# A fused graph-attention and state-space kernel: the middle stage reordered, the row copies moved to ScalarE, four lower bounds issued ahead of the next sums

## The chip, the cores and the metric

One Trainium2 chip, all eight of its cores. Each core computes 2 of the 16 batch elements, with no exchange between cores. The time is the device time of the slowest core, in microseconds; the kernel before takes 94.92 us (median of 3 runs, 94.6 to 95.18).

## The reference, cut to what matters

Two layers, each added to its input. The first is four steps of graph attention (the last step's context is combined with the input), the second a small state-space model. The first layer ends in x, from which the second starts.

```python
for t in range(4):                       # layer 1, per batch element, 128 entities, width 128
    xc = x_ctx; pl = lin(x_loc, w_pl); pc = lin(xc, w_pc)
    joint = concat(x_loc, xc, pl * pc)
    q, k, v = lin(joint, w_q), lin(joint, w_k) * pk(t), lin(joint, w_v) * pv(t)
    score = the sum over 4 edge types of where(adj == i, q @ w1 + k @ w2, 0), leaky, masked
    x_ctx = lin(concat(xc, softmax(score) @ v), w_mu)
x = x + lin(concat(x_loc, x_ctx), w_cb)

xr, gate = split(x @ W_in.T)             # layer 2, inner width 256, 16 states
xc = silu(causal_conv4(xr + t_emb) + b)  # depthwise, 4 taps along the 128 positions
xn = layernorm(xc)
Bm, Cm, dt = split(xn @ W_xproj.T)
Ad = 1 - tanh(A_log) * 0.01 * tanh(dt @ W_dt.T + b_dt)
Bd = Bm * min(norm(xn), 1)
h[s] = clip(h[s-1] * Ad[s] + Bd[s] * xn[s], -10, 10)     # 16 x 256 states, 128 positions
y[s] = Cm[s] @ h[s] + D * xn[s]
x = x + (y * silu(gate)) @ W_out.T
```

## The kernel before

It is written by hand, engine by engine: every engine (TensorE as `pe`, VectorE as `v`, ScalarE as `act`, GpSimd as `pool`, SyncE as `sp`) has its own list of instructions in a fixed order, and semaphores tie the lists together. There is no planner. An instruction that waits holds up everything behind it in its own list.

The attention takes eight slots, n = 0 to 7, one for each pair of step and batch element. Slot n makes the score rows and the values on TensorE (`rows_and_values`), and in the same slot TensorE turns the probabilities of slot n-1 (`turn`) and makes its context (`context`). `kept_context(n)` is the part of the next context that comes from the old one. VectorE takes the maximum over edge types out of banks 0 to 3 (ES), ScalarE makes the exponentials.

The middle stage follows, for batch elements b = 0 and 1: `convolve` (four taps, as matmuls of 256 columns into a bank, after the `condition` product), tanh and `silu_product` to XS, `turn_convolved` to XST, `project` to PRJ, the norm's root on GpSimd, XN, the decay (`step_times_a`, `decay`, `inverse_decay`, `turn_decay`), its running product (`products`, `turn_products`) and from it BT and CT, and the bounds Y3, split in three bf16 parts (`first_part`, `left_over`, `second_part`, `all_parts`).

The scan stage works on 16 units, 8 for each batch element; a unit is four groups of 8 channels by 16 states, 128 rows each. With the decay divided out, the recurrence becomes a running sum that is kept between two bounds. For each unit:
- E(u), the outer product of XN and BT, 128 x 512: on VectorE for units 0, 9 and 10, on GpSimd for 1 to 4, 8 and 11 (`outer_pool`), on ScalarE for 5 to 7 and 12 to 15, as 16 copies for a group of units (`outer_states`).
- `upper(u)` on TensorE: four products of E(u) with the triangle TRI and the upper bound, into one of four banks. It waits until the scan of unit u-4 has left the bank.
- HI(u): ScalarE copies that bank.
- `lower(u)` on TensorE: adds -2 times the bound to the same bank, so that it holds the lower limit. It waits for HI(u).
- `scan(u)` on VectorE: four scans of max and min over the bank and HI, to V(u).
- `weigh(u)` on GpSimd: V(u) times CR, over HI(u) (VectorE does unit 15).
- `collect(u)` on TensorE: sums over the states, into y.

TensorE's loop is upper(u), lower(u-1), then the work of the dictionary `side` for that u. Beside the units there is a linear part for each b: `skip_part` (XD, which is XQ times D) and `add_linear` (XQ by MT) open the two banks of y; XQ is XN with its channels in another order. XD is made on GpSimd by `skip(b)`, once `reorder(b, c)` has made both halves of XQ. After the last collects come the gate (Z), `project_out`, `result` and the store.

Convolutions use banks 2 and 3 before, gate products banks 0 and 1, and the units banks 0 to 3.

Of the kernel before, what the change touches and what calls it, by code (L numbers as in the profile page):

```python
# [17 lines left out]
ALU = mybir.AluOpType  # L18
ACT = mybir.ActivationFunctionType
AX = mybir.AxisListType  # L20

P = 128
# [6 lines left out]
OC = 2  # L29
# [6 lines left out]
GU = 4  # L36
# [14 lines left out]
NV = 6  # L51
WARM = (8, 6, 2, 1, 4, 4)
# [31 lines left out]
def build_program(nc, xT, adj, w128, mask, rows, ind, bits, small, w16, out):  # L84
    with ExitStack() as ctx:
# [151 lines left out]
        CONV_BANK, PROJ_BANK = (2, 3), (6, 7)  # L237
# [33 lines left out]
        def rest(b):  # L271

            return bank[4 + b][0:IROWS, 256:256 + S]

# [37 lines left out]
        def _(pe):  # L312
# [157 lines left out]
            def rows_and_values(n):  # L470
                if n > 0:
                    third_part(n)
                else:
                    pe.wait_ge(s["arep_ready"], 2)
                if n == 1:
                    pe.wait_ge(s["arep_b1_ready"], 2)
                if n < B:
                    score_rows(n, 0)
                score_rows(n, 1)
                if n >= B:  # L480
                    kept_context(n - 1)
                pe.wait_ge(s["pp_ready"], n + 1)
                score_rows(n, 2).then_inc(s["rows_product"], 1)
                value_part(n, 1)
                value_part(n, 2)

# [25 lines left out]
            def condition(b):  # L512

                mm(bank[CONV_BANK[b]][:, 0:DI], steps, TE[:, b, :], True, False)

            def convolve(b):

                pe.wait_ge(s["x1_ready"], b + 1)
                for k in range(TAPS):
                    x = mm(bank[CONV_BANK[b]][:, 0:DI], X1[:, b, k:k + S], WIN4[:, k, :], False, k == TAPS - 1)  # L520
                x.then_inc(s["conv_product"], 1)
# [33 lines left out]
            def upper(u):  # L555

                if u >= NBANKS:
                    pe.wait_ge(s["v_ready"], u - NBANKS + 1)
                elif u < B:
                    pe.wait_ge(s["xs_ready"], u + 1)  # L560
                else:
                    pe.wait_ge(s["gate_ready"], u - B + 1)
                if u > 0:
                    wait_e(pe, u)
                if u % UPB == 0:
                    pe.wait_ge(s["tri_ready"], u // UPB + 1)
                for g in range(GU):
                    if u == 0 and g == 0:
                        pe.wait_ge(s["e_dve_ready"], 1)
                    elif u == 0 and g == GU // 2:  # L570
                        wait_e(pe, u)
                    mm(scan_bank(u)[:, g * S:(g + 1) * S], E[:, u, g * P:(g + 1) * P], TRI[:, u // UPB, :], g == 0, False)
                if u % UPB == 0:
                    pe.wait_ge(s["y3_ready"], u // UPB + 1)
                mm(scan_bank(u), *bounds(u, 0), False, True).then_inc(s["hi_product"], 1)
# [54 lines left out]
            def project_out(b, c):  # L630
# [3 lines left out]
                if c == OC - 1:  # L634
# [10 lines left out]
            context(last - 1)  # L645
            values(last)
            pe.wait_ge(s["es_ready"], SLOTS)
            condition(0)
# [3 lines left out]
            condition(1)  # L652
            context(last)
            turn_convolved(0)
            gate(0)
            project(0)
            convolve(1)
            turn_decay(0)
            gate(1)
            turn_products(0)  # L660
            stay_warm(WARM[5], 2)

            side = {0: lambda: turn_convolved(1), 1: lambda: (project(1), rows_of_bc(0)), 2: lambda: (weights_everywhere(0), linear_part(0)),
                    3: lambda: turn_decay(1), 4: lambda: turn_products(1), 5: lambda: (skip_part(0), add_linear(0)),
                    7: lambda: (rows_of_bc(1), collects(0, 3)),
                    8: lambda: (weights_everywhere(1), linear_part(1), collect(3)), 9: lambda: (skip_part(1), add_linear(1)),
                    11: lambda: collects(4, 8), 13: lambda: [project_out(0, c) for c in range(OC)], 14: lambda: collects(8, 11), 15: lambda: collect(11)}
            for u in range(UNITS):
                upper(u)
                if u >= 1:  # L670
                    lower(u - 1)
                if u in side:
                    side[u]()
            lower(UNITS - 1)
# [6 lines left out]
        def _(v):  # L681
# [187 lines left out]
            def silu_product(b):  # L869

                v.wait_ge(s["conv_tanh"], b + 1)
                stt(XS[:, b, :], TH[:, b, :], 1.0, bank[CONV_BANK[b]][:, 0:DI], ALU.add, ALU.mult).then_inc(s["xs_ready"], 1)
# [66 lines left out]

            def outer_dve(u):  # L940
                v.wait_ge(s["bt_ready"], u // UPB + 1)
                v.wait_ge(s["xn_ready"], u // UPB + 1)
                if u == 0:
                    for first in (0, GU // 2):
                        outer(nc.vector, 0, first, GU // 2).then_inc(s["e_dve_ready"], 1)
                else:
                    outer(nc.vector, u).then_inc(s["e_dve_ready"], 1)
# [37 lines left out]
            silu_gate(0)  # L985
            step_times_a(0)
            decay(0)
            inverse_decay(0)
            products(0)
            silu_product(1)  # L990
            input_weights(0)
            outer_dve(0)
            growth(0)
            left_over(0)
            all_parts(0)
# [4 lines left out]
            silu_gate(1)  # L1000
            centre(1)
            scan(0)
            projections(1)
# [23 lines left out]
            for u in range(UPB + 1, UNITS):  # L1027
                scan(u)
                if u == UPB + 3:
                    gate(0, 1)  # L1030
                if u == UNITS - 2:
                    result(0)
                    gate(B - 1, 0)
# [7 lines left out]
        def _(act):  # L1041
# [68 lines left out]
            def conv_tanh(b):  # L1110
                act.wait_ge(s["conv_product"], b + 1)
                a_(TH[:, b, :], bank[CONV_BANK[b]][:, 0:DI], ACT.Tanh, scale=0.5).then_inc(s["conv_tanh"], 1)
# [39 lines left out]

            def upper(u):
# [17 lines left out]
            squares(0)  # L1171
            conv_tanh(1)
            running_sums(0)
            first_part(0)
            gate_tanh(1)
            second_part(0)
# [13 lines left out]
            outer_states(0, 12, 4)  # L1190
            first_part(1)
# [9 lines left out]
            outer_states(1, 4, 2)  # L1201
            upper(8)
# [10 lines left out]
        def _(pool):  # L1213
# [34 lines left out]
            def reorder(b, c):  # L1248

                pool.wait_ge(s["xn_ready"], b + 1)  # L1250
                nc.gpsimd.tensor_copy(XQ[:, b, c * P:(c + 1) * P].rearrange("p (g j q) -> p j g q", j=GU, q=CG),  # L1251
                                      XN[:, b, c * P:(c + 1) * P].rearrange("p (j g q) -> p j g q", j=GU, q=CG)).then_inc(s["xq_ready"], 1)

# [32 lines left out]
            pool.wait_ge(s["rest_ready"], 1)  # L1286
# [5 lines left out]
            for c in range(OC):  # L1292
                reorder(0, c)
            skip(0)
# [4 lines left out]
            outer_pool(8)  # L1299
            weigh(3)  # L1300
            outer_pool(11)
            weigh(4)
            reorder(1, 0)
            weigh(5)
            reorder(1, 1)
            weigh(6)
            skip(1)
            for u in range(7, UNITS - 1):
                weigh(u)
# [98 lines left out]
```

## Time and profile before

| | |
|---|---|
| median of 3 runs | 94.92 us (94.6 to 95.18) |
| the profiled execution | 95.18 us; span of its slowest core 93.4 us, of the others 92.2 to 93.4 |
| busy on the slowest core | PE 84.0 us (90%), DVE 65.0, POOL 46.9, ACT 41.1 |
| attention | to about 44 us of the span |
| middle stage | about 44 to 53 us |
| scan stage | 53.23 us (first sum of unit 0) to the end |

PE is TensorE, DVE VectorE, ACT ScalarE, POOL GpSimd; PEld is TensorE's weight load. Times of single rows are microseconds from the start of the slowest core's span. Matmuls are pipelined, so the time from one start to the next is less than the duration given for one. A busy share is an average; what sets the time is which wait ends last at a place.

### The profile page before, as it was taken

How to read it: one execution, taken by the hardware profiler on the slowest of the kernel's cores; microseconds unless marked ns; L12 is line 12 of the kernel's file. 1: busy time of each engine (PE TensorE's matmuls, PEld its weight loads, DVE VectorE, ACT ScalarE, POOL GpSimd, SP SyncE). 2: the span in 40 equal slices, each digit the busy share in tenths (PEclk: the TensorE clock that was granted, in tenths of full speed). 3: DMA queues.
4: the chain of work that ended last, by engine and by line, in shares of the span. 5: the costliest groups of instructions: out<-in, count | busy, mean ns of one | idle time of the engine just before them, and what ended most of it. 6: DMA issues, size and time to landing. Idle time of an engine off the chain costs nothing.

```text
span 93.4 us, 1998 instructions; the slowest of 8 cores (92.2 to 93.4 us)
## 1 busy us (share of the span) xinstructions
PE 84.0 (90%) x693; PEld 63.5 (68%) x693; DVE 65.0 (70%) x221; ACT 41.1 (44%) x127; POOL 46.9 (50%) x76
## 2 busy tenths in 40 slices
PE   5999998999996999999999999999999599999470
PEld 2437796877875779785877677877777397775230
DVE  4020559786788788678177888999989928675951
ACT  6002325534425243342444599996557635432000
POOL 3000106999996000000021199999999966496500
PEclk9999999999999999999999999999999999999997
DMA  1888167970000000000000000000000000000101
GB/s 37 153 208 264 61 160 174 186 274 4 0 0 0 7 0 0 4 0 0 0 7 0 0 0 4 4 0 0 7 0 0 0 0 7 0 0 0 28 0 28
DMA packets 2091, 3.77 MB, mean 40 GB/s; under 512 B 257, under 2 KB 1298, under 8 KB 2082
## 3 DMA queue, kind: packets, MB, share of 16 engines
q1 hardware_dynamic: 1648, 3.29, 13.9%
q10 hardware_dynamic: 434, 0.36, 1.6%
q8 instruction: 5, 0.08, 0.4%
q14 instruction: 4, 0.03, 0.1%
HBM read 3.52 MB, written 0.13 MB: 39 GB/s over the span
## 4 chain that ended last, share of the span: by engine, by line
PE 50%; POOL 18%; DVE 17%; issue 11%; ACT 0%; POOLq 0%; DVEq 0%
PE banks L314 49%; POOL HI L289 7%; POOL E L284 5%; DVE V L970 3%; DVE ES L773 3%; POOL XD L1257 2%; POOL XQ L1251 2%; POOL root L1262 1%; DVE L L689 1%; DVE L L686 1%; PE banks L416 1%; DVE HI L289 1%; DVE Z L689 1%; DVE WXG L686 1%; DVE EL L689 1%
## 5 line engine op out<-in xcount | busy, mean ns | idle before, releaser
L970 DVE TENSOR_TENSOR_SCAN V<-banks,HI 128x128 f32<-128x128 f32 x64 | 21.4, 399 | 5.3 <-PE banks L314 5.3
L289 POOL TENSOR_TENSOR HI<-V,CR 128x512 f32<-128x512 f32 x15 | 19.0, 1272 | 4.9 <-DVE V L970 4.8
L314 PE MATMUL banks<-TRI,E 128*128 128x128 f32 x128 | 17.6, 281 | 0.0
L314 PEld LDWEIGHTS banks<-TRI,E 128*128 128x128 f32 x128 | 15.8, 191 | 2.0 <-issue 1.3
L1043 ACT ACTIVATE HI<-banks 128x512 f32<-128x512 f32 x16 | 9.5, 592 | 10.7 <-PE banks L314 10.4
L1262 POOL TENSOR_TENSOR root<-root_of,consts 128x1 f32<-128x1 f32 x2 | 1.3, 653 | 18.8 <-DVE root_of L686 18.8
L314 PE MATMUL banks<-idle 128*128 128x512 bf16 x25 | 9.2, 512 | 1.0 <-DVE idle L691 1.0
L1043 ACT ACTIVATE E<-XN,BT 128x96 f32<-128x96 f32 (+1 forms) x32 | 10.0, 377 | 0.0
L314 PE MATMUL banks<-Y,BITS 128*128 128x512 bf16 x32 | 9.7, 380 | 0.3
L314 PE MATMUL banks<-XC,W 128*128 128x128 f32 x44 | 9.3, 293 | 0.0
L773 DVE TENSOR_REDUCE ES<-banks 128x128 f32<-128x512 f32 x8 | 5.5, 691 | 2.7 <-PE banks L314 2.7
L284 POOL TENSOR_TENSOR E<-XN,BT 128x512 f32<-128x512 f32 x6 | 6.3, 1064 | 2.1 <-DVE banks L689 2.1
L314 PEld LDWEIGHTS banks<-XC,W 128*128 128x128 f32 x44 | 6.7, 190 | 0.6 <-DVE WXC L689 0.2
L314 PE MATMUL banks<-HI,W 128*32 128x128 f32 x128 | 5.2, 279 | 1.6 <-POOL HI L289 1.4
L314 PEld LDWEIGHTS banks<-idle 128*128 128x128 bf16 x25 | 3.0, 132 | 4.6 <-issue 3.1
L314 PEld LDWEIGHTS banks<-HI,W 128*32 128x32 f32 x128 | 3.0, 109 | 3.9 <-POOL HI L289 1.9
L1043 ACT ACTIVATE U<-banks 128x128 f32<-128x128 f32 x8 | 2.2, 277 | 7.3 <-PE banks L314 7.3
L1043 ACT ACTIVATE EX<-EL,nmax 128x128 f32<-128x128 f32 x8 | 3.2, 402 | 4.2 <-DVE nmax L782 4.2
L1222 POOL CAST IDENT<-BITS 128x128 f32<-128x128 bf16 x1 | 0.3, 289 | 9.4 <-DMA BITS<-bits 9.4
L314 PE MATMUL banks<-R,L 8*128 8x128 f32 x64 | 4.0, 321 | 0.7 <-DVE L L686 0.2
L1043 ACT ACTIVATE PR<-EX,rsum 128x128 f32<-128x128 f32 x8 | 3.2, 402 | 3.1 <-DVE rsum L786 3.1
L314 PE MATMUL banks<-PP,AREP 128*104 128x128 f32 x16 | 3.5, 302 | 0.9 <-DVE PP L689 0.9
(175 smaller groups left out, 173.2 us busy)
## 6 DMA issues: line engine op xcount, KB each, us to landing
ROWS<-rows SPq DMA_DIRECT2D x1, 912.0 KB, 7.8
W<-w SPq DMA_DIRECT2D x2, 256.0 KB, 5.4
W<-w SPq DMA_DIRECT2D x1, 512.0 KB, 8.6
W<-w SPq DMA_DIRECT2D x2, 192.0 KB, 7.0
W<-w SPq DMA_DIRECT2D x1, 320.0 KB, 7.4
W<-w SPq DMA_DIRECT2D x1, 288.0 KB, 3.3
XT<-xT ACTq DMA_DIRECT2D x1, 128.0 KB, 4.3
ADJ<-adj ACTq DMA_DIRECT2D x1, 128.0 KB, 5.5
```

Source lines behind the costliest of these rows:

```text
L284: return e.tensor_tensor(E[:, u, first * P:(first + groups) * P].rearrange("p (g n c) -> p g n c", n=NST, c=CG), x4, b4, ALU.mult)
L289: return e.tensor_tensor(HI[:, u, :].rearrange("p (g t) -> p g t", g=GU), V[:, u % NV, :].rearrange("p (g t) -> p g t", g=GU), CR[:, u // ...
L314: return nc.tensor.matmul(o, a, b, start=start, stop=stop, **k)
L416: nc.tensor.transpose(bank[U_BANK[n % B]][:, TP], PR[:, n, :], ident).then_inc(s["p_turned"], 1)
L686: return nc.vector.tensor_scalar(o, a, s1, s2, op0) if op1 is None else nc.vector.tensor_scalar(o, a, s1, s2, op0, op1)
L689: return nc.vector.scalar_tensor_tensor(out=o, in0=a, scalar=sc, in1=b, op0=op0, op1=op1)
L773: nc.vector.tensor_reduce(ES[:, n, :], banks[:, 0:TYPES, cols(n % B)].rearrange("p k j -> p j k"), AX.X, ALU.max).then_inc(s["es_ready"], 1)
L970: x = nc.vector.tensor_tensor_scan(V[:, u % NV, cols(g)], scan_bank(u)[:, cols(g)], HI[:, u, cols(g)], 0.0, ALU.max, ALU.min)
L1043: return nc.scalar.activation(o, i, f, bias=bias, scale=scale, **k)
L1251: nc.gpsimd.tensor_copy(XQ[:, b, c * P:(c + 1) * P].rearrange("p (g j q) -> p j g q", j=GU, q=CG), XN[:, b, c * P:(c + 1) * P].rearrange(" ...
L1257: tt(XD[:, b, :], XQ[:, b, :], row("dskip"), ALU.mult).then_inc(s["xd_ready"], 1)
L1262: tt(root[:, 0, b:b + 1], root_of[:, 0, b:b + 1], consts[:, 3:4], ALU.pow).then_inc(s["norm_root"], 1)
```

## The change

It has these parts:
- The convolution's bank is that of U, bank 4 + b, columns 256 to 511, in place of banks 2 and 3. With it `condition(0)` goes ahead of `values(last)`, the wait for the last ES goes, and so does the wait of upper(0) and upper(1) for XS.
- In the slots from 2 on, `kept_context(n - 1)` goes from ahead of the wait for PP to behind the value parts.
- TensorE's middle stage: `turn_convolved(0)` ahead of `context(last)`, `condition(1)` behind `project(0)`, `turn_decay(0)` between the third and the fourth tap of convolution 1, four idle matmuls left out.
- VectorE: `silu_gate(0)` behind `inverse_decay(0)`, E(0) as two halves with `left_over(0)` between them, `silu_product(1)` behind the second half, `all_parts(0)` ahead of `growth(0)`, `silu_gate(1)` behind `scan(0)`.
- ScalarE: `first_part(0)` and `running_sums(0)` ahead of the tanh of convolution 1, `second_part(0)` ahead of the gate's.
- XQ is made on ScalarE (`reorder(b)`, two copies each) in place of GpSimd. GpSimd starts its outer products after the second half of E(0), not after the remainder, and `skip(b)` goes further back in its list.
- TensorE's loop: lower(u) goes ahead of upper(u+1) for u = 0, 7, 11, 13 and 14; `turn_decay(1)` and `turn_products(1)` one unit earlier, `skip_part(1)` and `add_linear(1)` from 9 to 10, collect(11) from 15 to 14.
- VectorE's `result(0)` and `gate(1, 0)` from behind scan 14 to behind scan 13.

```diff
+LOW_FIRST = (7, 11, 13, 14)
...
+        def convolved(b):
+
+            return bank[4 + b][:, DI:2 * DI]
...
                 score_rows(n, 1)
-                if n >= B:
-                    kept_context(n - 1)
                 pe.wait_ge(s["pp_ready"], n + 1)
                 score_rows(n, 2).then_inc(s["rows_product"], 1)
                 value_part(n, 1)
                 value_part(n, 2)
+                if n >= B:
+                    kept_context(n - 1)
...
-            def convolve(b):
-
-                pe.wait_ge(s["x1_ready"], b + 1)
-                for k in range(TAPS):
...
+            def convolve(b, first=0, last=TAPS):
+
+                if first == 0:
+                    pe.wait_ge(s["x1_ready"], b + 1)
+                for k in range(first, last):
+                    x = mm(convolved(b), X1[:, b, k:k + S], WIN4[:, k, :], False, k == TAPS - 1)
+                if last == TAPS:
+                    x.then_inc(s["conv_product"], 1)
...
                 if u >= NBANKS:
                     pe.wait_ge(s["v_ready"], u - NBANKS + 1)
-                elif u < B:
-                    pe.wait_ge(s["xs_ready"], u + 1)
-                else:
+                elif u >= B:
                     pe.wait_ge(s["gate_ready"], u - B + 1)
...
             context(last - 1)
+            condition(0)
             values(last)
-            pe.wait_ge(s["es_ready"], SLOTS)
-            condition(0)
             convolve(0)
             turn(last)
             kept_context(last)
-            condition(1)
+            turn_convolved(0)
             context(last)
-            turn_convolved(0)
             gate(0)
             project(0)
-            convolve(1)
+            condition(1)
+            convolve(1, 0, 3)
             turn_decay(0)
+            convolve(1, 3, TAPS)
+            turn_products(0)
             gate(1)
-            turn_products(0)
-            stay_warm(WARM[5], 2)
-
-            side = {0: lambda: turn_convolved(1), 1: lambda: (project(1), rows_of_bc(0)), 2: lambda: (weights_everywhere(0), linear_part(0)),
-                    3: lambda: turn_decay(1), 4: lambda: turn_products(1), 5: lambda: (skip_part(0), add_linear(0)),
+
+            side = {0: lambda: (turn_convolved(1), lower(0)), 1: lambda: (project(1), rows_of_bc(0)), 2: lambda: (weights_everywhere(0), linear_part(0), turn_decay(1)),
+                    3: lambda: turn_products(1), 5: lambda: (skip_part(0), add_linear(0)),
                     7: lambda: (rows_of_bc(1), collects(0, 3)),
-                    8: lambda: (weights_everywhere(1), linear_part(1), collect(3)), 9: lambda: (skip_part(1), add_linear(1)),
-                    11: lambda: collects(4, 8), 13: lambda: [project_out(0, c) for c in range(OC)], 14: lambda: collects(8, 11), 15: lambda: collect(11)}
+                    8: lambda: (weights_everywhere(1), linear_part(1), collect(3)), 10: lambda: (skip_part(1), add_linear(1)),
+                    11: lambda: collects(4, 8), 13: lambda: [project_out(0, c) for c in range(OC)], 14: lambda: collects(8, 12)}
             for u in range(UNITS):
                 upper(u)
-                if u >= 1:
+                if u >= 2 and u - 1 not in LOW_FIRST:
                     lower(u - 1)
                 if u in side:
                     side[u]()
+                if u in LOW_FIRST:
+                    lower(u)
...
-            silu_gate(0)
             step_times_a(0)
             decay(0)
             inverse_decay(0)
+            silu_gate(0)
             products(0)
+            input_weights(0)
+            outer_half(0)
+            left_over(0)
+            outer_half(1)
             silu_product(1)
-            input_weights(0)
-            outer_dve(0)
+            all_parts(0)
             growth(0)
-            left_over(0)
-            all_parts(0)
             output_weights(0)
             spread(1)
             moments(1)
             variance(1)
-            silu_gate(1)
             centre(1)
             scan(0)
+            silu_gate(1)
...
-                if u == UNITS - 2:
+                if u == UNITS - 3:
                     result(0)
                     gate(B - 1, 0)
...
+            def reorder(b):
+
+                act.wait_ge(s["xn_ready"], b + 1)
+                for c in range(OC):
+                    a_(XQ[:, b, c * P:(c + 1) * P].rearrange("p (g j q) -> p j g q", j=GU, q=CG),
+                       XN[:, b, c * P:(c + 1) * P].rearrange("p (j g q) -> p j g q", j=GU, q=CG), ACT.Copy).then_inc(s["xq_ready"], 1)
...
+            first_part(0)
+            running_sums(0)
             conv_tanh(1)
-            running_sums(0)
-            first_part(0)
+            second_part(0)
             gate_tanh(1)
-            second_part(0)
...
             outer_states(0, 12, 4)
+            reorder(0)
             first_part(1)
...
             outer_states(1, 4, 2)
+            reorder(1)
             upper(8)
...
-            pool.wait_ge(s["rest_ready"], 1)
+            pool.wait_ge(s["e_dve_ready"], 2)
             outer_pool(1)
             outer_pool(2)
             norm_root(1)
             outer_pool(3)
             outer_pool(4)
-            for c in range(OC):
-                reorder(0, c)
-            skip(0)
             weigh(0)
             cap_root(1)
             weigh(1)
             weigh(2)
             outer_pool(8)
+            skip(0)
             weigh(3)
             outer_pool(11)
             weigh(4)
-            reorder(1, 0)
             weigh(5)
-            reorder(1, 1)
             weigh(6)
+            weigh(7)
             skip(1)
-            for u in range(7, UNITS - 1):
+            for u in range(8, UNITS - 1):
                 weigh(u)
```

## Rows read from the trace of the kernel before

**Rows 1.** The page's chain that ended last: share of the span by engine.

```profile
PE 50%; POOL 18%; DVE 17%; issue 11%; ACT 0%; POOLq 0%; DVEq 0%
```

**Rows 2.** Busy time of each engine in two stretches of the scan stage.

```profile
core 2: us, PE busy (x) PEld busy (x) DVE busy (x) ACT busy (x) POOL busy (x), PEclk, DMA share, GB/s
60.00:67.80 7.80, 7.75 (x57) 5.92 (x55) 7.76 (x28) 5.89 (x19) 7.72 (x9) 1.00 0.01 2
...
74.00:80.00 6.00, 6.00 (x70) 5.06 (x71) 3.34 (x11) 2.27 (x8) 4.33 (x4) 1.00 0.01 3
```

**Rows 3.** Waits from 44 us on: total us, times, longest.

```profile
PE banks L314 <- POOL XD L1257: 1.1, 1, 1.1
...
DVE V L970 <- PE banks L314: 5.3, 6, 1.7
```

**Rows 4.** Timeline, slot 7: start us, us, engine, line, operation, tiles, count.

```profile
41.02 0.35 DVE L689 SCALAR_TENSOR_TENSOR PP<-banks,W,PL 128x128 f32<-128x128 f32 x1
41.03 0.39 PE L314 MATMUL banks<-XT,W 128*128 128x128 f32 x2
...
41.48 0.41 PE L314 MATMUL banks<-PP,AREP 128*104 128x128 f32 x2
...
42.26 0.30 PE L416 MATMUL banks<-IDENT,PR 128*128 128x128 f32 x1
...
42.59 0.50 PE L314 MATMUL banks<-R,L 8*128 8x128 f32 x8
```

**Rows 5.** Timeline, middle stage to the first units.

```profile
46.98 0.42 DVE L689 SCALAR_TENSOR_TENSOR XS<-TH,banks 128x256 f32<-128x256 f32 x1 [1.56 <-ACT TH L1043]
...
47.96 0.38 PE L526 MATMUL banks<-IDENT,XS 128*128 128x128 f32 x2
...
50.13 0.42 DVE L689 SCALAR_TENSOR_TENSOR GATE<-GATE,banks 128x256 f32<-128x256 f32 x1
...
51.29 0.38 ACT L1043 ACTIVATE TH<-banks 128x256 f32<-128x256 f32 x1 [0.54 <-PE banks L314]
...
52.45 0.17 DVE L683 TENSOR_TENSOR BT<-PRJ,banks 128x16 f32<-128x16 f32 x1
...
55.03 0.58 ACT L1043 ACTIVATE HI<-banks 128x512 f32<-128x512 f32 x1
55.05 1.13 PE L314 MATMUL banks<-TRI,E 128*128 128x128 f32 x8
```

**Rows 6.** Timeline: CR(0), GpSimd's list up to unit 8, and skip_part(0).

```profile
58.99 0.28 ACT L1043 ACTIVATE CR<-banks 128x128 f32<-128x128 f32 x1
...
59.43 0.73 POOL L1257 TENSOR_TENSOR XD<-XQ,ROWS 128x256 f32<-128x256 f32 x1
...
60.12 1.27 POOL L289 TENSOR_TENSOR HI<-V,CR 128x512 f32<-128x512 f32 x1
...
62.19 2.54 POOL L289 TENSOR_TENSOR HI<-V,CR 128x512 f32<-128x512 f32 x2
...
63.90 0.68 PE L314 MATMUL banks<-IDENT,XD 128*128 128x128 f32 x4
...
64.70 1.06 POOL L284 TENSOR_TENSOR E<-XN,BT 128x512 f32<-128x512 f32 x1
...
64.87 1.06 PE L314 MATMUL banks<-TRI,E 128*128 128x128 f32 x8
```

**Rows 7.** Timeline: VectorE's outer products of units 9 and 10, and GpSimd beside them.

```profile
69.02 0.78 DVE L284 TENSOR_TENSOR E<-XN,BT 128x512 f32<-128x512 f32 x1
...
71.37 1.26 POOL L289 TENSOR_TENSOR HI<-V,CR 128x512 f32<-128x512 f32 x1
...
71.71 1.48 DVE L284 TENSOR_TENSOR E<-XN,BT 128x512 f32<-128x512 f32 x1
```

**Rows 8.** Timeline: skip_part(1), the last lower bound, the last scan.

```profile
73.83 0.71 PE L314 MATMUL banks<-IDENT,XD 128*128 128x128 f32 x4 [1.10 <-POOL XD L1257]
...
86.41 0.39 PE L314 MATMUL banks<-Y,BITS 128*128 128x512 bf16 x1
...
87.63 1.36 DVE L970 TENSOR_TENSOR_SCAN V<-banks,HI 128x128 f32<-128x128 f32 x4
```

More of the change, by code:

```diff
@@ L236, in build_program @@
         PC, TP, VP, RP = slice(P, 2 * P), slice(2 * P, 3 * P), slice(3 * P, 4 * P), slice(P, 2 * P)
-        CONV_BANK, PROJ_BANK = (2, 3), (6, 7)
+        PROJ_BANK = (6, 7)
         def cols(b):
@@ L512, in condition @@
             def condition(b):
-                mm(bank[CONV_BANK[b]][:, 0:DI], steps, TE[:, b, :], True, False)
-            def convolve(b):
-                pe.wait_ge(s["x1_ready"], b + 1)
-                for k in range(TAPS):
-                    x = mm(bank[CONV_BANK[b]][:, 0:DI], X1[:, b, k:k + S], WIN4[:, k, :], False, k == TAPS - 1)
-                x.then_inc(s["conv_product"], 1)
+                mm(convolved(b), steps, TE[:, b, :], True, False)
+            def convolve(b, first=0, last=TAPS):
[5 more added lines that the diff above has]
+                    x.then_inc(s["conv_product"], 1)
             def turn_convolved(b):
@@ L871, in silu_product @@
                 v.wait_ge(s["conv_tanh"], b + 1)
-                stt(XS[:, b, :], TH[:, b, :], 1.0, bank[CONV_BANK[b]][:, 0:DI], ALU.add, ALU.mult).then_inc(s["xs_ready"], 1)
+                stt(XS[:, b, :], TH[:, b, :], 1.0, convolved(b), ALU.add, ALU.mult).then_inc(s["xs_ready"], 1)
             def silu_gate(b):
@@ L938, in output_weights, with outer_half @@
                 tt(CT[:, b, :], PRJ[:, b, NST:2 * NST], bank[4 + b][:, 400:400 + NST], ALU.mult).then_inc(s["ct_ready"], 1)
+            def outer_half(i):
+                v.wait_ge(s["bt_ready"], 1)
+                v.wait_ge(s["xn_ready"], 1)
+                outer(nc.vector, 0, i * GU // 2, GU // 2).then_inc(s["e_dve_ready"], 1)
             def outer_dve(u):
@@ L942, in outer_dve @@
                 v.wait_ge(s["xn_ready"], u // UPB + 1)
[L943 to L947, printed above, removed]
+                outer(nc.vector, u).then_inc(s["e_dve_ready"], 1)
             def causal(b):
@@ L1111, in conv_tanh @@
                 act.wait_ge(s["conv_product"], b + 1)
-                a_(TH[:, b, :], bank[CONV_BANK[b]][:, 0:DI], ACT.Tanh, scale=0.5).then_inc(s["conv_tanh"], 1)
+                a_(TH[:, b, :], convolved(b), ACT.Tanh, scale=0.5).then_inc(s["conv_tanh"], 1)
             def turned(b):
@@ L1247, in _ @@
                 tt(WIN4[:, k, :], w("winx"), row("conv", k * DI, (k + 1) * DI), ALU.mult).then_inc(s["win4_ready"], 1)
[L1248 to L1252, printed above, removed]
             def skip(b):
```

## The prediction, made before the change was run

> **What bounds the kernel now.** I read the page's chain of waits first: its time lies mainly on TensorE (PE), then POOL and DVE [rows 1]. The stretches then show where PE is full: from 60.0 to 67.8 us PE, DVE and POOL are all busy nearly throughout, from 74 to 80 us PE alone is [rows 2]. The lists of waits say who waits for whom: DVE's scans wait 5.3 us for PE, PE only 1.1 us in one place, for XD of batch 1 [rows 3]. So in the scan stage (53 us to the end) PE sets the pace, except where POOL is late. The timeline gives each step. Times below are those of the slowest core's span; the profiled execution took 95.18 us, 0.26 above the median of 94.92 of three runs, so I add differences to 94.92.
>
> **Attention slots.** kept_context(n-1) moves behind value_part in slots 2 to 7. In slot 7 its four passes (41.03 to 41.48) filled the time in which PE waited for PP, ready at 41.37, so the PP product can start only 0.06 earlier [rows 4]. Behind the values the kept product takes 0.45 (two rows of 0.22) just ahead of the turn, which started at 42.26; the values end near 42.12, so the turn comes at 42.57 and the scores at 42.80 where they had 42.59. That is +0.2 for slot 7. In slots 2 to 6 the product is one matmul of two passes (0.22) and lies inside the wait for the probabilities: 0, between -0.05 and +0.1 each.
>
> **First half of the middle stage.** The convolution of batch 0 gets a bank of its own and its condition product is done early; it starts about 0.1 earlier in spite of the +0.2. turn_convolved(0) no longer stands behind condition(1) and context(7): XS was ready at 47.40, the turn started at 47.96 [rows 5]. That is 0.56 for all that follows. silu_gate(0), 0.42 long, leaves the chain from the projection to the decay (about 0.3 of it was start to start). Against this the turn of the decay now stands behind six passes of convolution 1, about 0.25 late. Sum 0.1 + 0.56 + 0.3 - 0.25 = 0.7: BT(0) at 51.75 for 52.45. The four idle matmuls only filled PE's wait for E(0); dropping them is 0. Bounds for this lead: 0 to 1.1.
>
> **Where the lead goes.** lower(0) now stands ahead of upper(1), and it waits for HI(0). On ACT p2 follows the remainder, which DVE makes behind the first outer half (52.3 to 52.55); then p2, the gate's tanh and four E copies (1.1) stand ahead of HI(0). HI(0) runs 54.13 to 54.71, lower(0) at 54.8, upper(1) at 55.05: exactly where it was [rows 5]. PE gives back the lead in a wait of 0.7. DVE gets scan(0) more than a microsecond earlier, but PE doesn't need it. upper(2) comes about 0.25 earlier since lower(0) is done; the decay's turn of batch 1 moves ahead of upper(3) and takes that back, after CR(0).
>
> **XD(0): the new wait.** skip_part(0) stays in side 5 and waits for XD(0), which POOL made at 59.43, ahead of its first product; now skip(0) stands behind weigh 0 to 2, cap_root and outer_pool(8). POOL: units 1 to 4 from 52.95 end at 57.9, then it waits for CR(0), ready at 59.0 (59.27 before, minus the 0.25) [rows 6]. From there, by the recorded starts: weigh(0) with the cap root 62.19 - 60.12 = 2.07; two products 64.70 - 62.19 = 2.51; outer_pool(8) 1.06; XD 0.73: 6.37 in all, XD(0) at 65.4. PE reached the place at 63.90 and went on with upper(6) at 64.87; now it starts at 65.43 and upper(6) is at 66.4: +1.5. Even if POOL never waited for CR it would be ready at 64.2, so the bounds are +0.3 and +1.8; I take +1.5, as every term has its row. The copies XQ(0) on ACT are not in the trace of before; bounds are the 0.28 of CR and the 0.40 of a 128x128 copy with scale, two of them end by 63.0, and POOL needs them at 64.6, so either costs nothing; without that 1.6 of cover their excess would be paid in full. They push HI(4) to 63.8 and p1 of batch 1 to 63.3, both inside PE's pause.
>
> **XD(1) and unit 10.** The wait of 1.10 for XD(1) at 73.83 [rows 8] goes: skip_part(1) moves behind upper(10) and PE comes there about 76.0, XD(1) (behind weigh(7)) is ready at 75.1. What is late next is E(10), made by DVE. With everything 1.5 later, scan 6 runs from 69.25, E(9) from 70.5, scan 7 from 71.3 to 72.65, and E(10) wants to start at 72.8. weigh(7) starts on POOL the moment scan 7 ends. The trace shows what then happens: alone E took 0.78, beside a POOL product that had begun (71.37 to 72.63) it took 1.48 and ended at 73.19, 0.56 behind it [rows 7]. So E(10) ends at 73.98 + 0.56 = 74.55, and upper(10), which PE could start at 74.15, starts at 74.6: +0.45, bounds 0 and +0.8.
> The Trainium skill, "SBUF — State Buffer", section "SBUF: two separate sides", has a rule for this: a DVE instruction with two SBUF inputs and a GpSimd one take a shared port pair as an exclusive lock, and the later one blocks until the first is through. By that rule the wait is all of POOL's remainder (0.45 here); were the two to share the bandwidth it would be nearer half of it, some 0.25. The 1.48 agrees with the lock.
>
> **The late units.** LOW_FIRST 7 and 11 only exchange lower(u) and upper(u+1) on a PE that is full: 0 for PE. At 13 HI(13) is ready 0.15 late: +0.1. At 14 lower(14) and collect(11) stand ahead of upper(15); lower(15) moves by no more than the sum so far. But scan 15 stood behind scan 14: lower(15) began at 86.41, so scan 15 could have started at 86.84, and started at 87.63 [rows 8]. scan 14 now starts at 85.75 and is through in time: -0.8. result(0) and the gate move ahead of scan 14: 0. The end behind scan 15 is unchanged.
>
> **Sum.** +1.5 (XD(0)) - 1.1 (XD(1)) + 0.45 (E(10)) + 0.1 (unit 13) - 0.8 (scan 15) = +0.15; the first half gives 0. From 94.92: 95.1 us. By its terms this case lies between 94.6 and 95.6.
>
> **Rivals.** (a) Faster, 94.3: the lead of 0.7 isn't lost at HI(0) but reaches CR(0), at least by half (XD(0) 0.4 earlier), and E(10) gets in ahead of POOL (0.45). For it: ACT's four E copies could be overtaken only if the remainder comes earlier; DVE's leading half is 0.7 ahead. Against it: both follow fixed orders that repeat on every core. (b) Slower, 95.8: ScalarE becomes the bound ahead of HI(0). TRI, the tanh of the convolution (0.38, the other two alike) and the tanh of the gate all stand between p1 and the E copies now; before, 2.58 lay from BT(0) to HI(0) [rows 5], and I have 2.4 only because the remainder waits for DVE anyway. If instead they add their 0.7, HI(0), CR(0), XD(0) and upper(6) are each 0.7 later: 95.1 + 0.7. It decides from HI(0) starting after 54.5. (c) The pause at XD(0) isn't there, because PE is late there or POOL early: -1.5, about 93.6; nothing in the rows speaks for it. (d) The clock falls in that pause. The granted clock is 1.00, the upper level of 2.4 GHz, on both sides of the wait of 1.10 [rows 2], but the pause is now 1.6, and in the last 7 us, where PE stands still for longer, cores were granted 0.71 to 0.92; if 2 us of PE work behind the pause run at the lower level of 1.2 GHz, they take 2 more: 97.1. The Trainium skill, "TensorE: Matmul & The Clock Gate", section "HAM oscillation — how this bites in real kernels", says that idle gaps of PE make the gate fall back; the last stretch agrees, and no row shows it in the middle of the scans.
>
> **How the numbers follow.** Forecast 0.46, (a) 0.25, (b) 0.21, (c) 0.04, (d) 0.04. A measurement of this kernel tells 0.5% (0.47 us) from no change: faster is below 94.45, slower above 95.4. Of the forecast 0.36 lies within, 0.09 above and 0.01 below; of (a) 0.21 below, 0.04 within; (b) 0.17 above, 0.04 within; (c) faster, (d) slower: 0.26, 0.44, 0.30. Leaving out (c), (d) and the ends of (a) and (b), the range is 94.1 to 96.1.
>
> **What would show it.** The profile after should have PE idle some 1.6 us ahead of skip_part(0) with POOL's XD as releaser, no idle ahead of skip_part(1), E(10) on DVE near 1.2 to 1.5 us, PE idle 0.7 behind upper(0) with ACT as releaser, and scan 15 starting right after lower(15). If XD(0) doesn't hold PE, the prediction is wrong by more than a microsecond.

## The result: 0.4% faster, where a small loss was forecast

The changed kernel takes 94.90 us (median of 20 runs, 94.39 to 95.97), the kernel before 95.19 (20 runs beside them): ratio 0.9964, interval 0.9951 to 0.9978, so 0.34 us faster (0.0036 of 95.19). A second series, the run called control below, gave 0.9972 (0.9957 to 0.9987). The forecast was +0.15 us. The time lies in the range, but the sign is wrong.

The lines below are of the changed kernel in the control run, core 2, the core that the rows of before come from. The execution profiled first had one core at a lower granted clock (0.957, span 94.2 us) and is left aside. The cores start their real work at slightly different times from one execution to the next, so I compare distances from one event that the change doesn't touch, the score product of slot 1: 18.79 us before, 17.98 after. Where the kernel before was at time T, the changed one is level with it at T - 0.81.

The page's chain first (share of the span by engine). The page is of control's slowest core, core 6; core 2 has PE 69%, DVE 14%, POOL 7%:

```profile
PE 70%; DVE 14%; POOL 6%; ACT 4%; issue 3%; POOLq 0%; DVEq 0%
```

On core 2 PE's part rose from 50% to 69%, POOL's fell from 18% to 7% [rows 1]. Before, the chain ran mostly through POOL from 53.8 to 73.8 us; now it does so only from 58.6 to 64.9, up to XD(0). The list of PE's waits from 44 us on (total, times, longest):

```profile
PE banks L319 <- POOL XD L1268: 1.6, 1, 1.6
PE banks L319 <- ACT HI L1051: 1.3, 2, 0.7
PE banks L319 <- DVE HI L294: 0.7, 1, 0.7
...
PE banks L319 <- DVE E L289: 0.2, 1, 0.2
```

XD holds PE once for 1.6 us, as it did once before for 1.1 [rows 3], but it is XD(0) now. The two waits for ACT's HI are new: HI(0), since lower(0) stands ahead of upper(1), and HI(15), the last. The one for DVE's HI is collect(15), the last of PE's collects. E(10) does not appear (the 0.2 is E(0), at 52 us). The timeline of the places on which the forecast rested:

```profile
51.31 0.17 DVE L689 TENSOR_TENSOR BT<-PRJ,banks 128x16 f32<-128x16 f32 x1 [0.32 <-PE banks L557]
...
53.73 0.58 ACT L1051 ACTIVATE HI<-banks 128x512 f32<-128x512 f32 x1
...
54.37 0.39 PE L319 MATMUL banks<-Y,BITS 128*128 128x512 bf16 x1 [0.59 <-ACT HI L1051]
...
54.59 1.05 PE L319 MATMUL banks<-TRI,E 128*128 128x128 f32 x8
...
61.60 0.50 ACT L1051 ACTIVATE XQ<-XN 128x128 f32<-128x128 f32 x2
...
63.13 1.12 POOL L289 TENSOR_TENSOR E<-XN,BT 128x512 f32<-128x512 f32 x1
...
64.21 0.72 POOL L1268 TENSOR_TENSOR XD<-XQ,ROWS 128x256 f32<-128x256 f32 x1
...
64.98 0.71 PE L319 MATMUL banks<-IDENT,XD 128*128 128x128 f32 x4 [1.58 <-POOL XD L1268]
...
65.98 1.06 PE L319 MATMUL banks<-TRI,E 128*128 128x128 f32 x8
...
72.22 0.67 DVE L289 TENSOR_TENSOR E<-XN,BT 128x512 f32<-128x512 f32 x1
72.26 1.76 POOL L294 TENSOR_TENSOR HI<-V,CR 128x512 f32<-128x512 f32 x1 [0.29 <-DVE V L977]
...
73.58 1.05 PE L319 MATMUL banks<-TRI,E 128*128 128x128 f32 x8
73.78 1.37 DVE L977 TENSOR_TENSOR_SCAN V<-banks,HI 128x128 f32<-128x128 f32 x4 [0.88 <-PE banks L319]
...
74.90 0.61 PE L319 MATMUL banks<-IDENT,XD 128*128 128x128 f32 x4
...
86.14 0.39 PE L319 MATMUL banks<-Y,BITS 128*128 128x512 bf16 x1 [0.69 <-ACT HI L1051]
86.46 1.18 PE L319 MATMUL banks<-HI,W 128*32 128x128 f32 x24
86.57 1.36 DVE L977 TENSOR_TENSOR_SCAN V<-banks,HI 128x128 f32<-128x128 f32 x4 [0.82 <-PE banks L319]
```

To be seen, from the top: HI(0) 2.42 behind BT(0), then lower(0) waiting 0.59 for it and upper(1) behind (54.59); POOL's list ending in XD(0) at 64.93 and PE standing until 64.98, upper(6) only at 65.98; E(10) beginning 40 ns ahead of weigh(7) and taking 0.67, while weigh(7) takes 1.76 where one alone takes 1.27 [rows 6]; scan 15 right behind lower(15).

The same events as distances from the score product of slot 1, core 2:

| event | before | changed | difference |
|---|---|---|---|
| scores of slot 7 | 23.80 | 24.08 | +0.28 |
| BT(0) | 33.66 | 33.33 | -0.33 |
| upper(1) | 36.26 | 36.61 | +0.35 |
| upper(6) | 46.08 | 48.00 | +1.92 |
| upper(10) | 56.03 | 55.60 | -0.43 |
| upper(11) | 57.36 | 57.81 | +0.45 |
| lower(15) | 67.62 | 68.16 | +0.54 |
| HI of unit 15 on DVE | 70.24 | 69.99 | -0.25 |
| last OUT | 72.35 | 72.10 | -0.25 |

### The profile page after: what moved, and what is told of

Read it like the earlier page. It is cut to its first block, busy times and chain, and to the rows that moved or that the text cites. A ratio compares the mean times of both kernels' runs of the same rounds, so it can differ in the third digit from the quotient of the medians.

```text
span 94.2 us, 1990 instructions; the slowest of 8 cores (91.9 to 94.2 us)
## 1 busy us (share of the span) xinstructions
PE 83.8 (89%) x689; PEld 64.8 (69%) x689; DVE 64.9 (69%) x221; ACT 41.5 (44%) x131; POOL 45.7 (49%) x72
## 4 chain that ended last, share of the span: by engine, by line
PE 70%; DVE 14%; POOL 6%; ACT 4%; issue 4%; POOLq 0%; DVEq 0%
PE banks L319 68%; POOL HI L294 4%; DVE ES L779 3%; DVE PP L695 2%; ACT HI L1051 1%; DVE V L977 1%; POOL E L289 1%; ACT E L1051 1%; DVE L L692 1%; PE banks L421 1%; DVE HI L294 1%; POOL XD L1268 1%; DVE WX L808 1%; POOL root L1280 1%; DVE EL L695 1%
## 5 line engine op out<-in xcount | busy, mean ns | idle before, releaser
L294 POOL TENSOR_TENSOR HI<-V,CR 128x512 f32<-128x512 f32 x15 | 19.9, 1328 | 5.6 <-DVE V L977 4.4
L319 PE MATMUL banks<-Y,BITS 128*128 128x512 bf16 x32 | 10.6, 381 | 1.3 <-ACT HI L1051 1.3
L319 PE MATMUL banks<-XC,W 128*128 128x128 f32 x44 | 9.9, 309 | 0.0
L319 PEld LDWEIGHTS banks<-XC,W 128*128 128x128 f32 x44 | 7.7, 216 | 0.2
L319 PE MATMUL banks<-idle 128*128 128x512 bf16 x21 | 6.9, 468 | 1.0 <-DVE idle L697 1.0
L289 POOL TENSOR_TENSOR E<-XN,BT 128x512 f32<-128x512 f32 x6 | 6.4, 1075 | 2.0 <-DVE E L289 2.0
L319 PE MATMUL banks<-PP,AREP 128*104 128x128 f32 x16 | 4.1, 341 | 1.5 <-DVE PP L695 1.5
L319 PEld LDWEIGHTS banks<-Y,BITS 128*128 128x128 bf16 x32 | 3.1, 98 | 2.9 <-ACT HI L1051 2.1
L319 PEld LDWEIGHTS banks<-idle 128*128 128x128 bf16 x21 | 2.3, 122 | 3.7 <-issue 2.0
L1051 ACT ACTIVATE PT<-banks 128x128 f32<-128x128 f32 x8 | 2.2, 277 | 5.8 <-PE banks L421 5.8
```

The source lines that it names most:

```text
L289: return e.tensor_tensor(E[:, u, first * P:(first + groups) * P].rearrange("p (g n c) -> p g n c", n=NST, c=CG), x4, b4, ALU.mult)
L294: return e.tensor_tensor(HI[:, u, :].rearrange("p (g t) -> p g t", g=GU), V[:, u % NV, :].rearrange("p (g t) -> p g t", g=GU), CR[:, u // ...
L319: return nc.tensor.matmul(o, a, b, start=start, stop=stop, **k)
L1051: return nc.scalar.activation(o, i, f, bias=bias, scale=scale, **k)
```

## The experiments

All are edits of the changed kernel. In each table of results "core 2" is a distance in that run's trace, measured as above, against control. Runs of one series share their runs of the kernel before; control, late_e10, kept_back and low0_back are one series, skip_at_6, skip0_early and no_low14 the second, the others the third.

### control

> The changed kernel once more, as the yardstick for the runs beside it. It was 0.9964 of the kernel before; both theories expect 0.995 to 0.998 here.

Ratio 0.9972 (0.9957 to 0.9987). The gain is there again.

### late_e10: a memset ahead of E(10)

```diff
             causal(1)
+            nc.vector.memset(spare[:], 0.0)
             outer_dve(10)
```

`spare` is a new tile of 128 x 256 that nobody reads.

> One memset of 128x256 on VectorE between the causal product and E(10), so that GpSimd's weigh(7) has begun when E(10) wants to start. Theory A (the term of the sum that failed was who comes first: E(10) had started 40 ns ahead of weigh(7)): E(10) now takes 1.2 to 1.5 us instead of 0.68 and ends some 0.56 behind weigh(7), at about 74.1 us of core 2; upper(10), which started at 73.68, comes 0.4 to 0.5 later, and so does the end: +0.35 to +0.5 us on the changed kernel. Theory B (the order of the two would not have mattered, TensorE's place there has slack or the late units absorb it): 0 to +0.1 us.

Ratio 0.9990 (0.9973 to 1.0006), so +0.17 us on control; the end on core 2 +0.16. The run did not make what it was meant to make. The timeline:

```profile
72.66 1.98 POOL L295 TENSOR_TENSOR HI<-V,CR 128x512 f32<-128x512 f32 x1 [0.29 <-DVE V L978]
72.70 0.27 DVE L1033 MEMSET spare<- 128x256 f32 x1
72.90 0.62 DVE L290 TENSOR_TENSOR E<-XN,BT 128x512 f32<-128x512 f32 x1
```

The product on POOL begins first by the record, 40 ns ahead of the memset and 240 ns ahead of E(10), and is still the one that is drawn out, to 1.98; E(10) has its 0.62. POOL ends 1.12 behind E(10), as it does in control (74.02 and 72.90), so it was E(10) that it waited for last. Whether the memset held it until then, or E(10) got in first in spite of its later start, this run doesn't show. What E(10) behind weigh(7) costs stayed open. The 0.17 comes from XD(1), which stands behind weigh(7): skip_part(1) is 0.06 later, upper(11) 0.17.

### bn_e10: the same delay by an instruction that leaves POOL alone

```diff
             causal(1)
+            nc.vector.bn_stats(spare[:, 0:6], XN[:, 1, :])
             outer_dve(10)
```

Its result goes to a new tile that nobody reads.

> Between the causal product and E(10) VectorE reads XN once for statistics that nobody uses (one input, about 0.4 us), so that weigh(7) has begun on GpSimd some 0.35 us before E(10) wants to start, as weigh(6) had in the kernel before. Theory A (the one who begins first holds the other; in the changed kernel E(10) began 40 ns before weigh(7)): E(10) takes 1.2 to 1.5 us and ends 0.5 behind weigh(7), near 74.2 us of core 2; weigh(7) takes 1.27 and not 1.77; upper(10) is 0.4 to 0.6 later than in the changed kernel and the end 0.3 to 0.5 us later, so 1.000 to 1.003 of the kernel before. Theory B (VectorE wins whoever begins first): E(10) 0.7, upper(10) at most 0.1 later, the end 0 to 0.2 later, because only XD(1) moves.

Ratio 1.0046 (1.0017 to 1.0076): 0.7 us slower than the changed kernel (1.0046 - 0.9972 = 0.0074 of 95.2), slower even than the kernel before.

```profile
72.29 0.41 DVE L1033 BATCH_NORM_STATS2 spare<-XN 128x6 f32<-128x256 f32 x1
72.33 1.27 POOL L295 TENSOR_TENSOR HI<-V,CR 128x512 f32<-128x512 f32 x1 [0.29 <-DVE V L978]
72.63 1.52 DVE L290 TENSOR_TENSOR E<-XN,BT 128x512 f32<-128x512 f32 x1
...
73.56 1.17 POOL L1270 TENSOR_TENSOR XD<-XQ,ROWS 128x256 f32<-128x256 f32 x1
74.07 1.35 DVE L978 TENSOR_TENSOR_SCAN V<-banks,HI 128x128 f32<-128x128 f32 x4
...
74.29 1.13 PE L320 MATMUL banks<-TRI,E 128*128 128x128 f32 x8 [0.48 <-DVE E L290]
```

POOL begins 0.30 ahead of E(10), keeps its 1.27, and E(10) takes 1.52 and ends 0.55 behind it, at 74.15; PE waits for it (the row of upper(10) names DVE E). Against control upper(10) is +0.60 and upper(11) +0.67. The 0.41 of the added instruction alone would have cost PE nothing: E(10) ended at 72.89 in control and upper(10) began at 73.58, a slack of 0.69. So this is the mechanism that I forecast, at a higher price than the prediction's 0.45 and than the 0.3 to 0.5 expected here, and the changed kernel does not pay it, because there E(10) comes first by 40 ns.

### kept_back: kept_context where it was

```diff
                 score_rows(n, 1)
+                if n >= B:
+                    kept_context(n - 1)
                 pe.wait_ge(s["pp_ready"], n + 1)
                 score_rows(n, 2).then_inc(s["rows_product"], 1)
                 value_part(n, 1)
                 value_part(n, 2)
-                if n >= B:
-                    kept_context(n - 1)
```

> kept_context(n-1) goes back ahead of the wait for PP in the slots. Theory A (behind the value parts it costs the last slot 0.2 to 0.3 and the others 0.01 each, all of it on the path): -0.2 to -0.3 us on the changed kernel, about 0.994 of the kernel before. Theory B (the loss in the slots is paid back in the middle stage, where the chain from GpSimd sets the time): 0.

Ratio 0.9941 (0.9920 to 0.9961), 0.3 us faster than control. Core 2: slot 7 -0.24, BT(0) -0.31, the end -0.32. The loss in the slots is on the path to the end. PE in slot 7 of this run, where XT,W and XC,F are the kept product, ahead of PP again:

```profile
40.19 0.39 PE L319 MATMUL banks<-XT,W 128*128 128x128 f32 x2
40.41 0.39 PE L319 MATMUL banks<-XC,F 128*128 128x128 f32 x2
40.63 0.41 PE L319 MATMUL banks<-PP,AREP 128*104 128x128 f32 x2
...
41.41 0.30 PE L421 MATMUL banks<-IDENT,PR 128*128 128x128 f32 x1
41.74 0.50 PE L319 MATMUL banks<-R,L 8*128 8x128 f32 x8
```

From PP to the scores (R,L) it is 1.11 us; in the changed kernel it is 1.40 (40.66 to 42.06), since the two kept matmuls stand between the values and the turn.

### low0_back: lower(0) behind upper(1) again

```diff
-            side = {0: lambda: (turn_convolved(1), lower(0)), ...
+            side = {0: lambda: turn_convolved(1), ...
...
-                if u >= 2 and u - 1 not in LOW_FIRST:
+                if u >= 1 and u - 1 not in LOW_FIRST:
```

> lower(0) goes back behind upper(1). Theory A (TensorE's wait of 0.58 for HI(0) is on the path to CR(0), XD(0) and upper(6)): upper(1) 0.6 to 0.8 earlier, scan 0 about 0.8 later; CR(0) earlier by up to 0.6, XD(0) and the end by the same: -0.3 to -0.6 us. Theory B (the chain to CR(0) and the decay of batch 1 runs through scan 0 on VectorE, which gets late instead): 0 to +0.5 us.

Ratio 0.9959 (0.9944 to 0.9973): against control -0.12 us, within the intervals; core 2 says -0.15 at the end. upper(1) is 0.89 earlier, upper(2) 0.57, CR(0) 0.42, but upper(3) is where it was and XD(0) only 0.15 earlier. Both theories hold in part: PE's wait for HI(0) goes, and a wait of 0.7 for the decay of batch 1 takes its place:

```profile
PE banks L551 <- DVE ia L909: 0.7, 1, 0.7
```

scan 0 comes 0.4 later on VectorE, and behind it stand the projection and the decay of batch 1. So the exchange at unit 0 is nearly neutral.

### skip_at_6 and skip0_early: the pause at XD(0) from both ends

```diff
-                    3: ..., 5: lambda: (skip_part(0), add_linear(0)),
+                    3: ..., 6: lambda: (skip_part(0), add_linear(0)),
```

> skip_part(0) and add_linear(0) on TensorE go from behind lower(4) to behind lower(5), one unit later. Theory A (TensorE's pause of 1.57 us for XD(0) is on the path): upper(6) comes at about 63.4 instead of 66.1 us, the pause shrinks to 0.3 or less; the end gains until VectorE's scans 3 to 7 bind, -0.6 to -1.3 us on the changed kernel. Theory B (behind the pause the scans would have held TensorE anyway): -0.2 to 0 us.

```diff
             weigh(2)
-            outer_pool(8)
             skip(0)
+            outer_pool(8)
             weigh(3)
```

> skip(0) on GpSimd goes ahead of outer_pool(8). XD(0) is ready 1.1 us earlier, unit 8's E 0.7 later (needed at about 69 us, made by 65). Theory A (the pause is on the path): TensorE's pause falls from 1.57 to 0.5, -0.7 to -1.0 us. Theory B: -0.2 to 0 us.

skip_at_6: ratio 0.9931 (0.9904 to 0.9958). On core 2 PE's waits for XD fall from 1.6 us to 0.2, upper(10) is 1.17 earlier, upper(11) 0.66, the end 0.66. skip0_early: 0.9944 (0.9915 to 0.9974); the wait is 0.5, upper(10) 1.05 earlier, upper(11) 0.65, the end 0.65. By the ratios the gains on control are smaller, 0.39 us (0.0041 of 95.2) and 0.27 us, the second within the intervals, and below the -0.6 and -0.7 at which the first theory began. The median span of all cores does fall by 0.7 and 0.6 us (92.5 in control, 91.8 and 91.9 here), but the time is that of the slowest core, and in 5 and 7 of the 12 executions that is one granted 0.98 or less, in control in none. So the pause is on the path, and both edits lose a part of what they win between upper(10) and upper(11). The timeline of skip_at_6 shows where:

```profile
69.21 1.46 DVE L289 TENSOR_TENSOR E<-XN,BT 128x512 f32<-128x512 f32 x1
...
72.09 1.77 POOL L294 TENSOR_TENSOR HI<-V,CR 128x512 f32<-128x512 f32 x1 [0.29 <-DVE V L977]
...
73.82 0.72 POOL L1268 TENSOR_TENSOR XD<-XQ,ROWS 128x256 f32<-128x256 f32 x1
...
74.59 0.71 PE L319 MATMUL banks<-IDENT,XD 128*128 128x128 f32 x4 [0.16 <-POOL XD L1268]
```

Now it is E(9) that meets a running product of POOL (1.46), which holds scan 7 back, with it weigh(7), with it XD(1), and PE waits for that.

### skip1_at_9: the place of skip_part(1)

```diff
-                    ..., 10: lambda: (skip_part(1), add_linear(1)),
+                    ..., 9: lambda: (skip_part(1), add_linear(1)),
```

> skip_part(1) and add_linear(1) back behind lower(8), as before the change; XD(1) stays behind weigh(7). Theory A (TensorE sets the pace; it reaches the place at 73.8 us and XD(1) is there at 74.8): a wait of 1.0 to 1.2, and the end later by that less what lay behind upper(10): +0.8 to +1.2 us on the changed kernel. Theory B (late units have slack): below +0.3 us.

Ratio 1.0094 (1.0068 to 1.0120), +1.16 us on control (0.0122 of 95.2); PE's waits for XD are 2.6 us in two places; the end on core 2 +1.27. This part of the change is worth more than the whole.

### no_low14: the order at unit 14

```diff
-LOW_FIRST = (7, 11, 13, 14)
+LOW_FIRST = (7, 11, 13)
```

> LOW_FIRST without 14: lower(14) goes back behind upper(15). Theory A (scan 15 then stands behind a late scan 14 again): scan 15 starts 0.5 to 0.9 us behind the time that lower(15) allows, +0.4 to +0.8 us on the changed kernel. Theory B (lower(15) waits for ScalarE's copy anyway and gives the difference back): 0 to +0.2 us.

Ratio 1.0031 (1.0005 to 1.0057), +0.56 us by the ratios of two series, +0.41 on core 2. There the last lower bound comes 0.18 earlier and the HI of unit 15 on DVE 0.22 later, since scan 14 begins only at 86.36 and scan 15 behind it:

```profile
86.36 2.62 DVE L977 TENSOR_TENSOR_SCAN V<-banks,HI 128x128 f32<-128x128 f32 x8 [1.20 <-PE banks L319]
...
86.80 0.39 PE L319 MATMUL banks<-Y,BITS 128*128 128x512 bf16 x1 [0.47 <-ACT HI L1051]
...
89.02 0.69 DVE L294 TENSOR_TENSOR HI<-V,CR 128x512 f32<-128x512 f32 x1
89.19 0.42 PE L319 MATMUL banks<-HI,W 128*32 128x128 f32 x8 [1.43 <-POOL HI L294]
...
89.96 0.43 PE L319 MATMUL banks<-HI,W 128*32 128x128 f32 x8
```

Scans 14 and 15 are one row of eight. The further 0.2 between the HI of unit 15 and the last OUT is in TensorE's list. The late scan 14 makes weigh(14) late, collect(14) waits 1.43 for it, and behind it stand two gate products before collect(15) at 89.96. The HI of unit 15 was ready at 89.71, so collect(15) is 0.25 late; in control it starts 0.05 behind that HI (88.66 and 88.71).

### best_a and best_b: the waits found, taken away together

```diff
 kept_back's edit, skip_at_6's edit, and on GpSimd:
             weigh(6)
-            weigh(7)
             skip(1)
+            weigh(7)
 best_b: low0_back's edit as well
```

> Three edits on the changed kernel: kept_context back ahead of the wait for PP, skip_part(0) one unit later, and skip(1) ahead of weigh(7) on GpSimd, since skip_at_6 waited for XD(1) behind upper(10). Theory A (the three add up): -0.25, -0.65 and -0.4 to -0.6 us: 0.983 to 0.988 of the kernel before. Theory B (VectorE's scans bind once TensorE's pauses are gone, above all where E(9) or E(10) stands behind a product of GpSimd): 0.989 to 0.992.

> best_a with lower(0) behind upper(1) again. Theory A (CR(0) 0.5 earlier lets GpSimd run ahead): 0.1 to 0.3 us faster than best_a. Theory B (unit 3 waits for the decay of batch 1 either way): the same within 0.1 us.

best_a: 94.11 us, ratio 0.9882 (0.9856 to 0.9907). best_b: 93.87 us, ratio 0.9838 (0.9804 to 0.9873). Both beat both kernels. On core 2 the end is 1.08 us (best_a) and 1.22 us (best_b) ahead of control, so the difference between them is 0.14. The ratios are 0.42 us apart, but the slowest core was granted 0.98 in all six executions of best_a and 0.98 or less in two of best_b's six, so I go by core 2. XD is gone from PE's waits. best_a lies at 0.988, between what the two theories gave; the edits don't add up fully, as scans and outer products on VectorE follow closely (E is in PE's waits with 0.5 in two places).

## Why the sign was wrong, step by step

**E(10) behind weigh(7): +0.45 forecast, 0 measured. This is the step that failed.** I wrote that weigh(7) starts on POOL the moment scan 7 ends, and that E(10), behind the causal product, wants to start later. My times put weigh(7) 0.06 behind the end of scan 7 (73.98 - 1.27 = 72.71, against 72.65) and E(10) 0.15 behind it. The two starts are 72.22 for E(10) and 72.26 for weigh(7), and E(10) is 0.04 ahead on each of the eight cores. The trace of the kernel before has both distances:

```profile
67.98 1.27 POOL L289 TENSOR_TENSOR HI<-V,CR 128x512 f32<-128x512 f32 x1
...
70.25 1.36 DVE L970 TENSOR_TENSOR_SCAN V<-banks,HI 128x128 f32<-128x128 f32 x4 [0.45 <-PE banks L314]
...
71.53 0.27 DVE L683 TENSOR_TENSOR MT<-banks,TRI 128x128 f32<-128x128 f32 x1
...
85.97 1.36 DVE L970 TENSOR_TENSOR_SCAN V<-banks,HI 128x128 f32<-128x128 f32 x4 [0.95 <-PE banks L314]
...
87.48 1.26 POOL L289 TENSOR_TENSOR HI<-V,CR 128x512 f32<-128x512 f32 x1 [1.04 <-DVE V L970]
```

Scan 7 ends at 71.61, the causal product (MT) follows, and E(10) starts at 71.71 [rows 7]: 0.10. Scan 14 ends at 87.34 and GpSimd's product starts at 87.48: 0.14, as it does behind scans 9 to 13. So the order, by 0.04, could have been read there. I set two starts against each other by estimates that were off by more than their distance, and put the whole term on one side. bn_e10 shows that the price was rightly seen: with POOL first, E(10) takes 1.52, PE is 0.60 late and the kernel is 0.7 us slower, on the far side of the kernel before. The Trainium skill, "SBUF — State Buffer", section "SBUF: two separate sides", says that the one that starts first has the shared ports for its whole instruction; both orders are in these traces, 0.67 and 1.76 in control, 1.52 and 1.27 in bn_e10, and they agree with it. In late_e10 the recorded starts alone don't: there the one recorded first was held. The rule was used rightly, with the wrong one first. Two readings beside it were off without changing the term. The 0.78 that I called E alone wasn't: E(9) began at 69.02 beside a product of POOL that ran to 69.25, and ended 0.55 behind it. And the 0.45 is what would reach PE, not POOL's remainder, which by the sum's own times is 73.98 - 72.8 = 1.18.

**The first half: 0 forecast, +0.35 measured at upper(1).** The slots cost 0.28, of which 0.05 came from slots 2 to 6 (forecast 0.2 and 0). The lead at BT(0) was 0.33, not 0.7; with kept_context put back it was 0.65. Of the missing 0.37, 0.2 stood already at XS, which came 0.10 later than before and not 0.1 earlier. ACT's list took 2.42 from BT(0) to HI(0), forecast 2.4, and PE's wait was 0.59, forecast 0.7. So the mechanism is as told, and the loss in the slots, which I had counted once at the start, was not hidden anywhere behind.

**XD(0): a wait of 1.6 forecast, 1.58 measured.** POOL was ready with XD(0) where the sum of its list had it, counted from CR(0). upper(6) is 1.92 late and not 1.5, mostly since CR(0) itself was ready 0.32 later than I had put it (59.32 on the scale of before, for 59.0). The XQ copies on ACT took 0.50 for two and were done 2.1 us before XD(0) began: they cost nothing, as forecast.

**XD(1): -1.1 forecast, about -1.4 measured.** I took the idle time of PE's own row, 1.10 [rows 8]. The timeline of the kernel before has upper(9), upper(10) and upper(11) at:

```profile
71.13 1.16 PE L314 MATMUL banks<-TRI,E 128*128 128x128 f32 x8
...
74.82 1.06 PE L314 MATMUL banks<-TRI,E 128*128 128x128 f32 x8
...
76.15 1.05 PE L314 MATMUL banks<-TRI,E 128*128 128x128 f32 x8
```

From upper(9) to upper(10) it took 3.69, and a bare unit (1.33) with the skip and linear products (74.82 - 73.83 = 0.99) takes 2.32, so the wait cost 1.37. The two kernels side by side say the same: from upper(9) to upper(11) it is 5.02 before and 3.64 after. The idle time is shorter because a matmul's recorded duration reaches beyond the time at which the next one could start (0.38 against 0.22 from start to start here); what makes up the whole 0.27 I haven't separated. From upper(6) to upper(11) the changed kernel won 1.47. This error and that at upper(6), -0.37 and +0.42, hid each other, which is luck.

**Units 11 to 15: +0.1 forecast, +0.09 measured. Scan 15: -0.8 forecast, -0.79 measured.** But -0.8 isn't the worth of LOW_FIRST 14 alone. From the last lower bound to scan 15 it is 1.22 before, 0.85 in no_low14 and 0.43 in control. So 0.42 belongs to LOW_FIRST 14, and 0.38 to result(0) and the gate, which stood between scans 14 and 15 before (from the last scan of unit 14 to the first of unit 15, 0.69 before and 0.31 in no_low14) and which the prediction put at 0. The prediction also says that PE waits in one place only; to the end of the span the list of the kernel before has a longer wait than the one for XD(1), `PE banks L314 <- POOL HI L289: 1.4, 1, 1.4`. That is collect(14) waiting for weigh(14), behind the late scan 14. It is gone in control and back in no_low14.

Together on core 2: 1.92 - 1.47 + 0.09 - 0.79 = -0.25, and the forecast's own terms without E(10) give -0.30. The measured median moved by -0.34. Of the rivals, (a) had E(10) first as one of its two parts, but its other part, the lead kept as far as CR(0), did not come, and CR(0) was 0.06 late; (b) named HI(0) after 54.5 as its mark, and HI(0) came at 53.73, which is 54.54 on the scale of before; yet the cause that (b) gives isn't there, as ACT's own part was 2.42, and BT(0) was late instead. (c) and (d) didn't come: the pause is there, and the clock stayed at its upper level through it, granted 1.00 in the stretch from 59.2 to 67.0 us:

```profile
59.20:67.00 7.80, 6.22 (x46) 4.80 (x45) 6.59 (x21) 4.86 (x17) 7.71 (x9) 1.00 0.01 2
```

## What to carry to other kernels

Where a sum turns on which of two engines reaches a shared resource first, and they are less apart than a semaphore takes, read both distances from rows of the same kind (here 0.10 and 0.14) before you order them; where no row has them, put both orders in the range, with the full price on one. A margin of 0.04 us held on all eight cores here, but 0.41 us more work on one engine turned it round (bn_e10). When a chain of work on an engine is shortened at one end, look at what stays queued on the engine that feeds it: XD(0) moved from early to late in GpSimd's list cost all that the moved XD(1) won. Read a wait's cost from start to start of the units around it, not from the idle time of one row.

## What the runs showed of the hardware

- VectorE's outer product and GpSimd's product, with two inputs each from SBUF, ran one after the other (control, bn_e10). The second one still ended about 0.55 us (VectorE) or 1.13 us (GpSimd) after the first, less than its own 0.67 and 1.27, so 0.12 to 0.14 us of it lay inside the wait.
- A recorded start doesn't decide the order alone. GpSimd was held in late_e10, where it is recorded 40 ns ahead of a memset and 240 ns ahead of the outer product behind it. It went first when it began 300 ns ahead of the outer product (bn_e10), 340 ns ahead [rows 7], or, with XD(1), 290 ns ahead (best_a). No run has a start between these without the memset.
- From the end of a scan on VectorE to the start of GpSimd's product that waits for it, it took 0.14 us, six times over in the kernel before (units 9 to 14).
- The statistics instruction with one input from SBUF left GpSimd's product at 1.27 us beside it; the memset was followed by one of 1.98.
